# Reordered scores, series and expert waits in an attention and mixture-of-experts kernel, and scatters spread one per tile

## The diff under test

Five edits. GpSimd: of the last unit's eight scatters two go after the stores of tile 5 and one after those of each of tiles 6 to 11; before, two went after each of tiles 5 to 8. The last unit's unused advance of `unit_start` is left out. ScalarE: in an expert tile the second half's `high` comes before the results of the tile before, not after. VectorE: in a unit the last two steps of 1/Z (`front_rz`) come before the place of the last unit's rows. TensorE: `scores(u, 3)` comes before the values of unit u+2. TensorE: `down` waits for each half of the hidden rows when it comes to it, not for all of the tile at the start.

```diff
@@ gpsimd
+            def scatter(u, b, s):
+                pool.indirect_dma_start(by_expert, bass.IndirectOffsetOnAxis(ap=rows_to[u % 2][:, s, b:b + 1], axis=0),
+                                        token_rows[u % 2][:, b, s, :], None).then_inc(dispatched[u % 2], 16)
...
-                if 5 <= i < 5 + UB:
-                    dispatch(UNITS - 1, [i - 5])
+                if i == 5:
+                    pool.wait_ge(row_lo_done, TOP * UNITS)
+                    pool.wait_ge(weights_done, TOP * UNITS)
+                    pool.wait_ge(rows_to_done, UNITS)
+                    pool.wait_ge(row_id_done, UNITS)
+                    scatter(UNITS - 1, 0, 0)
+                if 5 <= i < 4 + UB * TOP:
+                    scatter(UNITS - 1, (i - 4) // TOP, (i - 4) % TOP)
@@ scalar, tile_step
                     high(i, k, 0)
+                    if size(i) == TB:
+                        high(i, k, 1)
                 if at_least(i, 1):
                     results(i - 1, (k - 1) % 4)
-                if before_end(i) and size(i) == TB:
-                    high(i, k, 1)
@@ vector, body
                 mask_scores(u, 3)
+                front_rz(u)
                 if not first(u):
                     tail_place(u - 1)
-                front_rz(u)
@@ tensor, body
+                scores(u, par, 3)
                 if u < UNITS - 2:
                     front_values(u + 2, par, 0)
-                scores(u, par, 3)
@@ tensor, down
-                pe.wait_ge(lo_done, blocks(i + 1))
...
                 for c in range(IC):
+                    if c % per == 0:
+                        pe.wait_ge(lo_done, blocks(i) + c // per + 1)
```

More of the change, by code:

```diff
@@ L527, in dispatch @@
                     for s in range(TOP):
-                        pool.indirect_dma_start(by_expert, bass.IndirectOffsetOnAxis(ap=rows_to[u % 2][:, s, b:b + 1], axis=0),
-                                                token_rows[u % 2][:, b, s, :], None).then_inc(dispatched[u % 2], 16)
+                        scatter(u, b, s)
+            def scatter(u, b, s):
+                pool.indirect_dma_start(by_expert, bass.IndirectOffsetOnAxis(ap=rows_to[u % 2][:, s, b:b + 1], axis=0),
+                                        token_rows[u % 2][:, b, s, :], None).then_inc(dispatched[u % 2], 16)
             def body(u, par):
```

## The program it belongs to

```python
def step(sums, inp):                 # causal linear attention
    q_t, k_t, v_t = inp              # q_t, k_t are elu(.) + 1
    sums = sums + jnp.einsum('bhd,bhk->bhdk', k_t, v_t)
    return (sums, jnp.einsum('bhdk,bhd->bhk', sums, q_t))
Z = jnp.cumsum(qp, axis=1)
out = (res / Z).reshape(N, L, -1)    # then @ Wo + bo
...
bids = _sigmoid(x @ conf_w.T + conf_b) * wealth
top_bids, selected_experts = jax.lax.top_k(bids, 2)
combine = sum over the two of one_hot(selected) * softmax(top_bids)
...
x = x + xattn(layernorm(x), ctx)
x = x + sum over experts of combine_e * down_e(silu(gate_e(xn)) * up_e(xn)), xn = layernorm(x)
```

## The kernel as it stood

| | before |
|---|---|
| median of 3 runs | 366.49 us |
| profiled execution | 365.45 us, span 363.7 us |
| PE busy | 295.2 us (81%) |
| DVE busy | 277.2 us (76%) |
| ACT busy | 230.3 us (63%) |
| POOL busy | 216.4 us (59%) |
| PE, DVE busy from 100 to 120 us | 16.75, 19.31 of 20 us |
| PE, DVE busy from 260 to 280 us | 20.00, 13.11 of 20 us |

### One profiled run, no edit

How to read it: one execution, slowest core, us unless ns; L and a number is a source line. 1 busy time by engine, 2 the same in 40 slices (tenths; PEclk the granted TensorE clock), 3 DMA queues, 4 the chain that set the end, 5 groups by cost and what they waited for, 6 DMA issues and landing times.

```text
span 363.7 us, 12299 instructions
## 1 busy us (share of the span) xinstructions
PE 295.2 (81%) x4430; PEld 245.1 (67%) x4430; DVE 277.2 (76%) x770; ACT 230.3 (63%) x464; POOL 216.4 (59%) x301
## 2 busy tenths in 40 slices
PE   7788887969697878777998899999999899897200
PEld 5565665748475656556787789888999899797100
DVE  5888999999999999894775677876665566554265
ACT  3686959777786869613548776566767676565200
POOL 6301147787879788887587758776565565453300
PEclk9999999999999999755599999999999999999755
DMA  7412220505050320110243314555675766321099
GB/s 236 157 41 108 76 75 15 178 16 189 18 179 30 96 68 17 38 39 32 44 82 84 60 32 97 151 108 162 148 232 159 151 217 147 71 64 29 11 353 329
DMA packets 47722, 39.45 MB, mean 108 GB/s; under 512 B 32550, under 2 KB 39084, under 8 KB 47664
## 3 DMA queue, kind: packets, MB, share of 16 engines
q1 hardware_dynamic: 43344, 30.20, 29.8%
q0 software_dynamic: 4320, 8.47, 7.7%
HBM read 15.16 MB, written 12.21 MB: 75 GB/s over the span
## 4 chain that ended last, share of the span: by engine, by line
DVE 39%; PE 28%; SPq 8%; issue 7%; ACT 7%; DMA 6%; POOL 3%; POOLq 0%; DVEq 0%; ACTq 0%
DVE Pm L884 9%; DVE w_lo L955 3%; PE bank L1345 3%; DVE stats L808 3%; PE bank L1364 3%; DVE Vexp L856 3%; PE scores L1204 3%; DMA w_hi<-by_token 2%; PE bank L1366 2%; PE bank L1347 2%; PE bank L1346 2%; PE bank L1365 2%; PE scores L1347 2%; PE scores L1345 2%; PE scores L1346 2%
## 5 line engine op out<-in xcount | busy, mean ns | idle before, releaser
L601 POOL DMA_INDIRECT by_token<-y_sb,row_meta x71 | 77.9, 1098 | 54.9 <-ACT y_sb L761 40.2
L528 POOL DMA_INDIRECT by_expert<-token_rows,rows_to x64 | 68.3, 1067 | 22.1 <-issue 17.7
L1117 DVE TENSOR_TENSOR Kexp<-hid,hid_hi 128x512 f16<-128x512 f32 x71 | 49.3, 695 | 35.2 <-ACT hid_hi L777 34.3
L1111 DVE SCALAR_TENSOR_TENSOR hid<-scores,silu 128x512 f32<-128x512 f32 x71 | 48.1, 688 | 18.7 <-PE scores L1347 14.9
L1204 PE MATMUL scores<-qT,Kexp 32*128 32x128 f32 (+1 forms) x1024 | 39.9, 295 | 19.7 <-DVE Pm L884 17.9
L777 ACT ACTIVATE hid_hi<-hid 128x512 f16<-128x512 f32 x71 | 44.6, 628 | 16.6 <-DVE hid L1111 14.9
L1204 PEld LDWEIGHTS scores<-qT,Kexp 32*128 32x128 f32 x1024 | 35.2, 203 | 29.3 <-DVE Pm L884 25.3
L770 ACT ACTIVATE silu<-bank 128x512 f32<-128x512 f32 x71 | 41.9, 595 | 18.0 <-PE bank L1347 17.9
L1364 PE MATMUL bank<-w_hi,hid_hi 128*128 x248 | 43.2, 219 | 1.8 <-DVE Kexp L1117 1.8
L1366 PE MATMUL bank<-w_hi,Kexp 128*128 x248 | 43.1, 219 | 0.0
L1365 PE MATMUL bank<-w_lo,hid_hi 128*128 x248 | 43.1, 219 | 0.0
(11 more groups left out here) (291 smaller groups left out, 730.8 us busy)
## 6 DMA issues: line engine op xcount, KB each, us to landing
w_raw<-in_w_pack_dram SPq DMA_DIRECT2D x8, 768.0 KB, 4.5
x_all<-in_x_tok_dram SPq DMA_DIRECT2D x8, 256.0 KB
cT<-in_ctx_t_dram SPq DMA_DIRECT2D x8, 256.0 KB
w_hi<-by_token SPq DMA_DIRECT2D x4, 512.0 KB, 7.3
w_lo<-by_token SPq DMA_DIRECT2D x4, 512.0 KB, 7.9
out_dram<-x_all SPq DMA_DIRECT2D x8, 256.0 KB, 6.3
by_expert<-pad_row SPq DMA_DIRECT2D x9, 130.0 KB
by_token<-y_sb,row_meta POOLq DMA_INDIRECT x71
```

Source lines behind the costliest of these rows:

```text
L528: pool.indirect_dma_start(by_expert, bass.IndirectOffsetOnAxis(ap=rows_to[u % 2][:, s, b:b + 1], axis=0), token_rows[u % 2][:, b, s, :], N ...
L601: pool.indirect_dma_start(by_token, bass.IndirectOffsetOnAxis(ap=row_number[:, i % METAS, s, 1:2], axis=0), y_sb[:, k, s, :], None, bounds ...
L1117: dve.tensor_tensor(hid_lo[:, k % 2, slot, :], hid[:, slot, :], hid_hi[:, k % 2, slot, :], ALU.subtract).then_inc(lo_done, 1)
```

## On the chip

Slower: a run takes 1.2% more time than it did.

| | before | after |
|---|---|---|
| median of 33 runs each, in turn on the same chips | 366.19 us | 370.19 us |
| profiled execution | 365.45 us, span 363.7 us | 367.69 us, span 366.0 us |

The ratio is 1.0115, with a 95% interval of 1.0088 to 1.0141: the changed kernel is about 4.2 us slower. The profiled execution is one of its quicker ones, so its span shows only 2.3 us of that.

What follows compares the result with a forecast made beforehand. VectorE was taken to bound the attention, nearly full TensorE with SyncE's queue of loads behind it the expert part. +5.5 us, less 0.8, less some unseen slack, gave about +4.1 us: 370.6 us, range 367.0 to 373.0.

Steps and rivals of the forecast that it cites:

- The late load: SyncE's load of tile 16: last scatter ends near 245.7, lands at 247.8, load near 248.5 instead of 243.02, 5.5 us late.
- slack: SyncE's queue in the expert part: some unseen slack, taken off the sum of +5.5 less 0.8 to reach about +4.1 us.
- The queue without slack: SyncE's queue, tiles 16 to 30: it hardly waits for anyone, so time lost at tile 16 comes back at tile 30.
- Where the delay is paid: TensorE doesn't stop at tile 16, wanted only near 252.7; the 5.5 us delay stays in the queue to tile 30.
- The reordered expert tiles: ScalarE's reordering with the split wait: 0.7 to 0.9 us gained behind tile 30; some 1.3 us ahead of the load swallowed.
- The attention units: VectorE sets the pace (19.31 of 20 us busy); earlier scores and earlier 1/Z take no work from it: zero.
- The rival: SyncE's queue has hidden slack and absorbs the late load; reordering's 2 us remain: 364.5 us; faster by over 0.2%: 0.14.

## Afterwards

### Why the prediction was right, and where its steps were off

The main cause: with the scatters spread one per tile, the last one is issued behind the stores of tile 11, at 246.76 us where it was 237.60. The load of tile 16 waits for all eight scatters, so SyncE stands still for 4.4 us and loads tile 16 8.10 us after tile 15 where it was 2.79. SyncE's queue waits for nothing from there to 330 us, in the kernel before as in the changed one, so it has no waiting time from which to make the delay up. TensorE pays it: it begins tile 16 at the same time in both traces and tile 30 2.8 us later. Runs with parts of the change show that each link is needed. The spread alone took 371.2 us against 365.3 us before. The reorderings without the spread ran at 0.998 of before. One scatter alone moved from behind tile 8 to behind tile 11 took 370.4 against 366.1 us, and behind tile 9 it took 365.6. And with the nine pairs of weight copies issued by ScalarE, so that SyncE has some 20 us to spare, the spread changed nothing: 365.3 us with it, 365.6 without. That last pair doesn't tell the time of issuing the copies from the traffic of their transfers.

Point by point:

- **The direction and the size.** Forecast was 370.6 us, 4.1 us more; measured is a ratio of 1.0115, 4.2 us more (median 370.19 us). Right in direction and mechanism; that the size fits so closely is in part luck. The sum was 5.5 us for the late load, less 0.8 for the expert tiles, less about 0.6 of slack, a term taken from no row. The late load alone cost 5.8 us by the medians and 6.7 by the ratio, and what stands against it includes a gain in the attention that was put at nothing.
- **The late load.** Forecast was that the last scatter ends near 245.7, lands 2.1 us later, and tile 16 is loaded near 248.5. In the trace it was issued at 246.76, landed after 2.27 us, and tile 16 was loaded at 249.86. That is 1.4 us more than forecast, as much as this trace was late already at tile 13 (236.03 against 234.63). But two errors cancel in it. The scatter was issued 2.0 us later than the forecast had it (246.76 against 244.7). And its landing was counted from the end of the issue, where the rows give it from the start, which put about 1 us too much. The place in GpSimd's unbroken row of issues was right.
- **The queue without slack.** Forecast was that SyncE's queue carries the delay. Right in the main: with the copies out of the queue the same late load cost nothing. The queue isn't rigid, though. Tile 16 was loaded 6.84 us later than in the trace of before and tile 30 only 2.35 us later; against the kernel with the reorderings and the scatters put back it was 5.0 and 3.5 us. And a gap that was 1.4 us longer, with the one scatter behind tile 9, shows no cost (0.9997, up to 1.003).
- **Where the delay is paid.** Forecast was tile 30 alone, because there the kernel before stopped for rows. Wrong in detail: the new stops are at tiles 18, 21 and 27, for 1.61, 0.90 and 0.53 us, and at tile 30 there is none. The forecast had 2.96 us for the rows of tile 30 to come; in the changed kernel the load of tile 21, issued at 271.16, takes 4.32 us and that of tile 27, issued at 297.14, takes 4.09 us in the chain. All three, and the load of tile 30 in the kernel before, are issued right behind a pair of weight copies, and what makes one land later than another wasn't tried. That tile 16 itself wouldn't stop TensorE was nearly right: it stands still there for 0.52 us, before for 0.67.
- **The reordered expert tiles.** Forecast was 0.7 to 0.9 us back behind tile 30, the rest swallowed. The traces bear out the first: from the start of tile 31 to that of tile 32 TensorE takes 3.61 us before and 2.68 us after the change. With the scatters put back it takes 2.68 too, and in the kernels without the reorderings 3.60 or 3.61. In the measured time the size isn't settled: with the scatters put back the four reorderings ran at 0.998 of before, with an interval from 0.9928 to 1.0032. The spread alone stands at 1.0183 and the whole change at 1.0115, which would fit a gain of about 2.5 us, but the two were compared with different runs of the kernel before.
- **The attention units.** Forecast was zero. This step failed, as I looked for work removed from VectorE and not for the gaps between its instructions. The step from one unit's `oT` to the next fell from 20.23 us (91.21 to 111.44) to 20.00 us (92.09 to 112.10), which over six units is about 1.4 us. With the scatters put back it was 20.00 us again, and with the spread alone 20.23 us, so it belongs to the reorderings. Which of them does it wasn't tried, but 0.17 of the 0.23 us lie where VectorE's own reordering acts: from the end of the last mask to `oT` it is 2.15 us before and 1.98 after. (`oT` is the unit's result, scaled by 1/Z.)
- **The rival.** The strongest other way was that the queue has hidden slack, seen in issues of 2 us where others take 1.2, and takes up the late load (364.5 us). The time rules out that it takes up all of it: the spread alone cost 5.8 us. The view of the queue's waits, empty from 244 to 330 us, speaks against it, but it isn't the whole answer, as the 2.35 us at tile 30 show: long issues can hide as much as waits do.

The Trainium skill, page "DMA: Bandwidth & Descriptors", section "Issuing engines are not separate DMA queues", says that issuing from several engines only saves the sequencer's time to initiate a transfer, "which is usually small relative to the DMA itself". The runs agree with the first part: with the copies issued by ScalarE, SyncE had some 20 us of waits and the time stayed (365.57 us, ratio 1.0017). The second part can mislead here. A load of a pair and its row numbers take SyncE about 2.6 us and a pair of weight copies about 2.5 us, and these fill its queue without a wait for 86 us; with the copies there the late scatter cost 5.8 us, without them nothing.

### What to carry to other kernels

Smoothing a backlog on one engine moves the last item of the batch later, and a consumer that waits for the whole batch sees only the last item: look up who waits for it and when it gets there. Then look whether the waiter has any waits behind that point. Here the issuing queue without waits handed most of a delay on, while the same queue with 20 us of waits took it up at the price of one stop of 2 us that the time doesn't show. Moving the copies to another engine was worth nothing here until something was late. And before a stop is put down to a change, look whether the kernel before stops at the same place under another name, as TensorE did at tiles 16 and 24.

### What the runs showed of the hardware

- An attention unit takes longer where TensorE's granted clock is lower, although VectorE is busy some 96% of it. In the kernel with the copies on ScalarE the units ran at 20.2 us while the granted clock was 1.00, and at 20.5 us (93.69 to 114.22) while it was 0.93; its code is that of before there. With the spread alone one unit took 20.23 us at 1.00 and the next 20.54 us at 0.92. In windows (length, busy time of PE, PEld, DVE, ACT and POOL, then the granted clock, DMA share and GB/s):

```profile
40.00:60.00 20.00, 16.67 (x326) 12.34 (x325) 19.31 (x72) 15.63 (x32) 7.51 (x16) 1.00 0.21 68
...
100.00:120.00 20.00, 17.79 (x325) 13.31 (x322) 19.11 (x70) 15.40 (x31) 15.61 (x24) 0.93 0.29 94
```

  The 0.93 is a mean of stretches at 2.4 and at 1.2 GHz. Before it fell, TensorE had been busy for 16.67 of 20 us, as in the first row; in the kernel before, just as busy (16.61 to 16.84), it kept 1.00 until 140 us. This may be part of the scatter of 8 us between runs of one kernel, in which the gain of the reorderings isn't seen. That wasn't tried.

- A transposed load's issue on SyncE mostly takes 1.2 us, but now and then 2 us or more (2.03 us at 243.02 before, 2.21 us at 241.76 after, 2.56 us at 259.60 before). Between the loads of tiles 16 and 30 such issues, of all kinds, add up to about 6 us in the trace of before and 1 us in that of after, and with them the stretch takes 64.55 and 60.06 us. In a queue without waits such an issue delays what follows. What makes it long wasn't tried.
